# Triangle output: both products of a chunk on one engine, and VectorE's two products in one instruction

## What was changed

Before, GpSimd made turns 2, 5, 7, 10, 13 and 15 of each step, so in six of the eight chunks one product came from each engine. After, it makes both products of chunks 1, 4 and 6 (turns 2, 3, 8, 9, 12, 13). VectorE has both products of the other five chunks and makes them in one instruction of 128 x 4096, into two slots that lie side by side; that instruction is issued on even turns only and waits until both slots are free. The numbers of products on either engine and of slots stay as they were.

```diff
     WS, WP = 6, 2
-    POOL_TURNS = (2, 5, 7, 10, 13, 15)
+    POOL_TURNS = (2, 3, 8, 9, 12, 13)
...
                     if w >= WS:
-                        dve.wait_ge(pv_done, dve_turn(w - WS) + 1)
-
-                    nc.vector.tensor_tensor(W[:, w % WS], V2[:, c * LC:(c + 1) * LC, :],
-                                            psum[:, V1[s % 2], None, a * C:(a + 1) * C].broadcast_to([P, LC, C]),
-                                            ALU.mult).then_inc(w_done, 1)
+                        dve.wait_ge(pv_done, dve_turn(w + 1 - WS) + 1)
+                    both = [P, 2, LC, C]
+                    nc.vector.tensor_tensor(W[:, w % WS:w % WS + 2], V2[:, None, c * LC:(c + 1) * LC, :].broadcast_to(both),
+                                            psum[:, V1[s % 2], :].rearrange("p (a n) -> p a n", a=2)[:, :, None, :].broadcast_to(both),
+                                            ALU.mult).then_inc(w_done, 2)
...
-                    if turn + DVE_AHEAD < MINE and (turn + DVE_AHEAD) % TURNS in DVE_TURNS:
+                    if turn % 2 == 0 and turn + DVE_AHEAD < MINE and (turn + DVE_AHEAD) % TURNS in DVE_TURNS:
                         product(turn + DVE_AHEAD)
```

## The program it belongs to

```python
q = (x @ Wq).reshape(B, N, N, H, dk)
k = (x @ Wk).reshape(B, N, N, H, dk)
v1 = (x @ Wv1).reshape(B, N, N, H, dk)
v2 = (x @ Wv2).reshape(B, N, N, H, dk)
scores = jnp.einsum('bijhd,bjlhd->bijlh', q, k) / jnp.sqrt(jnp.float32(dk))
att = jax.nn.softmax(scores, axis=2)
out = jnp.einsum('bijlh,bijhd,bjlhd->bilhd', att, v1, v2)
attn_out = out.reshape(B, N, N, D) @ Wo
h = layer_norm(x + attn_out, g_agg, be_agg)
h = layer_norm(jax.nn.relu(h @ W1 + b1) @ W2 + b2 + h, g_out, be_out)
```

## Where the time went without the edit

| | |
|---|---|
| time, median of 3 | 1769.91 us (1766.72 to 1779.54) |
| span of the profiled execution, slowest core | 1760.8 us (eight cores: 1736.8 to 1760.8) |
| TensorE matmul busy | 1587.1 us, 90% |
| VectorE busy | 1213.8 us, 69% |
| ScalarE busy | 920.2 us, 52% |
| GpSimd busy | 716.8 us, 41% |
| GpSimd's products | first starts at 187.2 us, last at 731.5 us |

### Profiler output for the unedited kernel

The page is one execution under the profiler, slowest core; times in us unless marked ns, Lnnn a source line. Parts: engine busy times, 40 slices in busy tenths (PEclk is TensorE's granted clock), DMA queues, the critical chain, the costliest instruction groups (busy, mean ns, idle before and its releaser), DMA issues. The chain is left out here.

```text
span 1760.8 us, 42600 instructions; the slowest of 8 cores (1736.8 to 1760.8 us)
## 1 busy us (share of the span) xinstructions
PE 1587.1 (90%) x17480; PEld 1395.0 (79%) x17480; DVE 1213.8 (69%) x1812; ACT 920.2 (52%) x2123; POOL 716.8 (41%) x315
## 2 busy tenths in 40 slices
PE   6997699999999999956999999999998999985667
PEld 5884478888889888844999999999996798882556
DVE  2337798888888888617876876786646676645565
ACT  3665244555555555535566556556566555552334
POOL 1002798888888998705021101101102311015550
PEclk9998799999999999975999999999999899996888
DMA  3336411111111111013710000000102302026982
GB/s 79 68 67 186 105 39 38 40 45 48 35 41 49 44 34 38 19 47 119 251 42 26 1 26 27 3 25 26 31 1 65 109 3 82 23 74 213 327 291 102
DMA packets 96704, 127.15 MB, mean 72 GB/s; under 512 B 19205, under 2 KB 78489, under 8 KB 96505
## 3 DMA queue, kind: packets, MB, share of 16 engines
q1 hardware_dynamic: 84617, 81.23, 16.6%
q0 software_dynamic: 11888, 43.13, 7.3%
HBM read 81.85 MB, written 42.47 MB: 71 GB/s over the span
## 5 line engine op out<-in xcount | busy, mean ns | idle before, releaser
L833 POOL TENSOR_TENSOR W_pool<-V,v 128x2048 f32<-128x2048 f32 x96 | 494.6, 5203 | 84.5 <-PE psum L566 55.0
L809 DVE TENSOR_TENSOR W<-V,psum 128x2048 f32<-128x2048 f32 x160 | 401.0, 2555 | 6.5 <-ACT v L689 6.5
L1091 PE MATMUL psum<-attention_V_hi,attention_e_hi 128*128 128x258 f32 x1024 | 293.8, 287 | 4.4 <-DVE layer_y L1228 4.0
L1095 PE MATMUL psum<-attention_V_hi,attention_e_lo 128*128 128x258 f32 x1024 | 289.9, 283 | 0.0
L1093 PE MATMUL psum<-attention_V_lo,attention_e_hi 128*128 128x256 f32 x1024 | 288.3, 282 | 0.0
L1271 DVE TENSOR_TENSOR attention_e_lo<-attention_e,attention_e_hi 128x512 fp32r<-128x512 f32 x256 | 185.9, 729 | 106.2 <-ACT attention_e_hi L1161 105.9
L1160 ACT ACTIVATE attention_e<-psum 128x512 f32<-128x512 f32 x256 | 152.9, 597 | 189.7 <-PE psum L1044 189.4
L1091 PEld LDWEIGHTS psum<-attention_V_hi,attention_e_hi 128*128 128x128 f32 x1024 | 194.5, 190 | 15.8 <-issue 6.5
L1093 PEld LDWEIGHTS psum<-attention_V_lo,attention_e_hi 128*128 128x128 f32 x1024 | 195.1, 190 | 9.8
L1095 PEld LDWEIGHTS psum<-attention_V_hi,attention_e_lo 128*128 128x128 f32 x1024 | 194.4, 190 | 0.0
L566 PE MATMUL psum<-W,att 128*32 128x256 f32 x2560 | 179.6, 401 | 5.3 <-DVE W L809 5.3
(11 more groups left out here) (250 smaller groups left out, 3244.6 us busy)
## 6 DMA issues: line engine op xcount, KB each, us to landing
corners_dram<-attention_zeros SPq DMA_DIRECT2D x20, 512.0 KB, 15.9
e_dram<-S SPq DMA_DIRECT2D x16, 512.0 KB
att<-e_dram SPq DMA_DIRECT2D x64, 128.0 KB, 2.8
x_dram<-layer_y SPq DMA_DIRECT2D x10, 512.0 KB, 5.3
x_in<-in_x_dram SPq DMA_DIRECT2D x32, 128.0 KB, 2.1
x_in<-in_x_dram SPq DMA_DIRECT2D x64, 64.0 KB, 2.9
x_row<-in_x_dram SPq DMA_DIRECT2D x32, 128.0 KB, 2.1
x_dram<-xn SPq DMA_DIRECT2D x32, 128.0 KB, 2.1
```

The source lines that it names most:

```text
L809: nc.vector.tensor_tensor(W[:, w % WS], V2[:, c * LC:(c + 1) * LC, :], psum[:, V1[s % 2], None, a * C:(a + 1) * C].broadcast_to([P, LC, C] ...
L833: nc.gpsimd.tensor_tensor(W_pool[:, w % WP], V2[:, c * LC:(c + 1) * LC, :], v1[:, s % 2, a, None, :].broadcast_to([P, LC, C]), ALU.mult).t ...
L1091: nc.tensor.matmul(psum[:, j, 0:C + 2], e_hi[:, k % RING, part], V_hi[:, k, :], start=first, stop=False)
L1095: m = nc.tensor.matmul(psum[:, j, 0:C + 2], e_lo[:, k % RING, part], V_hi[:, k, :], start=False, stop=final)
```

## A guess before measuring

TensorE was taken to bound the stage. No gain from VectorE's longer instruction plus 10 us of TensorE waiting for GpSimd's second product gave 1770 + 10 = 1780 us, with a range of 1764 to 1798 us.

## Measured

Slower: a run takes 1.4% more time than it did.

The changed kernel is slower: the ratio of its runs to those of the kernel before is 1.0142, with a 95% interval of 1.0091 to 1.0192. The lowest time after is 1778.83 us, the lowest before 1764.95 us. In four of the six executions of the changed kernel, the profiled one among them, a part of the chip had a lower granted clock, so the ratio rests on the other two alone, and the rows are shown for core 2, whose die was undisturbed (span 1780.0 us at a mean clock of 0.947, beside 1756.4 us at 0.949 for the same core before).

What follows compares the result with a forecast made beforehand.

Steps and rivals of the forecast that it cites:

- The main cause: GpSimd's two slots come free together, so TensorE stands still once a step for the second product, 15 times: 10 us.
- the other two distances: TensorE from turn 2 to 8 and from turn 8 to 12: 2.7 and 0.6 us to spare, so no wait.
- that stop: TensorE's wait for GpSimd's second product after the distance from turn 12 to next turn 2: 0.7 us a step.
- the way to a slower end that the prediction gave: GpSimd's products slow to about 5.6 us beside VectorE's long instruction: 27 us over 15 steps, giving 1797 us.
- The second term of that way: With GpSimd's products at about 5.6 us, the distance from turn 8 to turn 12 lacks 0.3 us.
- VectorE's statistics may come up to 2.5 us later, covered by the distance: On VectorE, statistics delayed up to 2.5 us by the long instruction still precede TensorE's next use: no cost expected.
- The fixed cost saved falls into idle time: VectorE's instruction of 4096 takes 5.0 us, close to two of 2.55; the saving falls into VectorE's idle time, gaining none.

## Review

### Why the prediction was right, and where its sizes were off

**The main cause was named.** The kernel got slower because TensorE stands still for 0.9 to 1.0 us in each step for GpSimd's second product. A turn is TensorE's use of one product; turns 2c and 2c+1 belong to chunk c. The prediction said that GpSimd's two slots, freed together by one chunk, leave GpSimd too little time for the next two products, so that TensorE stands still once a step at turn 3, after the shortest of three distances. The changed kernel does that: in the step looked at, TensorE begins turn 3 1.95 us after turn 2 in place of 0.95 (1.82 in the mean of core 2), once a step, and the step takes 35.9 to 36.0 us in place of 35.0. The new list of GpSimd's turns alone gave the same step of 36.0 us and the same idle time ahead of turn 3, 0.79 us in the step looked at. A third slot added to that took it back to 35.0 us and made the kernel as fast as before, 1.0005. With two slots and GpSimd on chunks 0, 2 and 5 (shortest distance 10.9 us instead of 10.1) the step was 35.2 us. At the other two distances, for which 0.6 and 2.7 us to spare were predicted, nothing waited in the steady steps. In the first two steps, in which TensorE has less other work between the chunks, it waited there too (7.1 us in all on core 2, where the kernel before lost 5.7 us in the same way), which the prediction left out.

**The term that was mis-sized is that stop: 0.7 us predicted, 0.9 to 1.0 us measured.** It was summed as GpSimd's start 1.34 us after turn 12 began plus two products of 5.2 us, less the distance of 10.1 us and the 0.94 us between turns 2 and 3. The start is right (1.33 us, from 431.26 to 432.59) and so is the distance (10.08 us). The two products of this place take 5.69 and 5.02 us, together 10.64 us (their records overlap a little) where twice the mean of all is 10.4, and turn 3 begins 0.06 us after the second has ended: 1.33 + 10.64 + 0.06 is 12.03 us in place of 11.74. The slow one of the two was slow before the change as well. GpSimd's product for turn 2 on the slowest core of the kernel before:

```profile
425.45 5.53 POOL L833 TENSOR_TENSOR W_pool<-V,v 128x2048 f32<-128x2048 f32 x1 [2.25 <-PE psum L566]
```

So the mean hid what this place costs. This also speaks against the way to a slower end that the prediction gave, that GpSimd's products slow to 5.6 us beside VectorE's long instruction: their mean on core 2 is 5.17 us, not above that of before, and with short instructions and the new turns the product for turn 2 took 5.69 us too. (The second term of that way was 0.2 us and not 0.3, which makes 25 us in place of 27.)

Over the stage the loss was 16.3 us in place of 10. Some 2.8 us of it fall before the steady steps: TensorE's first feed-forward product begins at 243.4 us in place of 240.6 in the mean. The new turns alone gave 1.3 us of that, and the kernel with its old turns and the first product of VectorE twice as long 2.0 us. The rest is 14 steps of nearly 1.0 us.

**"VectorE's statistics may come up to 2.5 us later, covered by the distance" was not right in general.** In the changed kernel it did no harm that shows, but only since TensorE was late itself. Once a third slot took the stop at turn 3 away, TensorE waited up to 1.0 us a step ahead of the second feed-forward product for a statistic that stood on VectorE behind two long instructions (10.1 us); the kernel stayed at 1.006. With short instructions in the same kernel that wait was gone too. So the change holds two losses of about 1 us and 0.7 us a step that overlap: the first alone gives steps of 36.0 us, the second alone 35.7 us in the mean, both together 35.9 to 36.0 us.

**"The fixed cost saved falls into idle time" held.** VectorE's products took 385 us where they took 401 on the slowest core before, and nothing of it reached the end, since TensorE and not VectorE bounds the stage. Only 6 or 7 us of the 16 come from the long instruction; the new turns alone, with short instructions, brought 391 us. With the old list of turns and some long instructions the steps stayed at 35.0 us.

**The total.** Predicted were 1780 us, and the larger chance was put on a change within 1%; measured was 1.4% (0.9 to 1.9), which is 1795 us, inside the range and beyond that 1%. That it lies inside is in part luck: the upper end of the range came from the slow products of GpSimd that did not show. The 16.3 us of the stage explain 0.9%. The rest, some 9 us, stays open. The ratio rests on two executions. In one of them two cores took 1785 and 1796 us and the other two of that die 1767 and 1768 us, and what held the two was not tested. The fastest run after lies 13.9 us over the fastest before, close to the stage's loss, and with the new turns alone, where the stage lost 15.2 us, the two runs took 11 and 16 us more. The part of the program behind the stage also differs from core to core without any change: before, it took 1021.5 us on core 1 at a granted clock of 0.93 and 997.5 us on core 4 at 0.95.

The Trainium skill (Perfetto Trace Analysis, Optimization Strategy) says that a gap that repeats on the engine that should be saturated can mean that there is not enough SBUF or PSUM for the next tile. The traces agree: 0.4 to 0.8 us of idle time at the same turn of each steady step (core 2), and with a third slot none from the fourth step on (cores 1 and 2). With the two slots used at other turns most of the loss went as well, 0.25 us a step being left.

### What to carry to other kernels

Two slots are a double buffer only if they come free at different times: when the consumer takes both in one go, the producer's time for both, plus the hand-over, must fit into the shortest distance between takings (and the little time until the second is asked for), not into the average (31 us of GpSimd's work in a step of 35 looked safe). So check each distance between uses, and weigh it with the durations of that place rather than with the mean. And when a fix brings back less than the wait it removed, look at the next place where the same engine waits: here an in-order queue with two long instructions ahead of a short, urgent one hid behind the first wait, and putting the urgent one ahead by hand made it worse (36.7 us a step in place of 35.7), since it then waited itself and held up the long ones. Short instructions in that queue took the wait away (35.0 us).

### What the runs showed of the hardware

The same instructions took different times at different places of a step: GpSimd's product of 128 x 2048 from 4.5 to 6.1 us, and VectorE's of 128 x 4096 from 4.42 to 5.33 us (core 2 of the changed kernel). At one place the time repeats: in twelve steady steps GpSimd's product for turn 12 took 5.12 to 5.14 us, that for turn 13 4.68 to 4.76 us and that for turn 2 5.47 to 5.79 us. It is not simply that one slows the other: from 390.20 us GpSimd took 4.69 us and from 390.70 us VectorE 4.42 us, near the lowest of both, side by side. What else it hangs on was not tested. One instruction of 4096 took 4.85 us in the mean on that core. Two of 2048 took some 5.1 us with the old turns, but 5.0 us with the same new turns (2 x 2.50), so merging saves about 0.15 us and the new places 0.1 us.
